# Differential attention: score matmuls on the 64 partitions of their own branch, interleaved with score matmuls of the other branch

**Profile.** One profiled execution on the slowest core, in us unless ns is written; L12 is line 12 of the kernel. 1 busy time (PEld: TensorE's weight loads), 2 busy tenths in 40 slices (PEclk: granted clock), 3 DMA queues, 4 the chain that ended last, 5 costly groups with the idle time before them and its releaser, 6 DMA issues. The chain is left out here.

```text
span 5167.6 us, 66394 instructions
## 1 busy us (share of the span) xinstructions
PE 4650.0 (90%) x22840; PEld 3275.8 (63%) x22840; DVE 2158.8 (42%) x4083; ACT 2097.5 (41%) x3141; POOL 1398.8 (27%) x729
## 2 busy tenths in 40 slices
PE   5888888889898885888888699999999999999999
PEld 4655555555565542333333488888888888888887
DVE  4554445445454434777777222222222222222222
ACT  2444444444444442444444333333333333333333
POOL 1111111111111102222221244444444444444443
PEclk9999999999999996888888899999999999999999
DMA  1000000000000004444342323224233333233322
GB/s 41 14 15 15 14 14 14 15 23 16 17 14 15 15 14 107 116 121 118 113 115 86 143 99 134 99 100 139 99 133 102 133 102 133 100 133 105 115 100 80
DMA packets 147700, 398.05 MB, mean 77 GB/s; under 512 B 21793, under 2 KB 47777, under 8 KB 147105
## 3 DMA queue, kind: packets, MB, share of 16 engines
q1 hardware_dynamic: 147488, 395.44, 23.7%
HBM read 298.36 MB, written 44.04 MB: 66 GB/s over the span
## 5 line engine op out<-in xcount | busy, mean ns | idle before, releaser
L1726 POOL TENSOR_TENSOR f_w_lo<-f_w_raw,f_w_hi 128x1536 fp32r<-128x1536 f32 x264 | 923.5, 3498 | 1318.9 <-ACT f_w_hi L1738 1318.9
L1775 DVE TENSOR_TENSOR f_h<-f_act_g,f_u 128x512 f32<-128x512 f32 x264 | 181.5, 687 | 1458.7 <-PE f_u L1803 1416.3
L428 ACT ACTIVATE d_probs<-d_e 128x512 f32<-128x512 f32 x768 | 447.9, 597 | 515.4 <-PE d_e L742 340.7
L565 DVE TENSOR_REDUCE d_mx<-d_m 128x2 f32<-128x256 f32 (+1 forms) x1024 | 548.5, 555 | 243.2 <-PE d_m L729 221.2
L722 PE MATMUL d_m<-d_k_st,d_q_st 128*128 128x256 f32 x2048 | 506.8, 334 | 78.7 <-DVE d_rot_s L557 37.9
L1749 ACT CAST f_h_hi<-f_h 128x512 fp32r<-128x512 f32 x264 | 163.8, 621 | 945.9 <-DVE f_h L1778 945.9
L1738 ACT CAST f_w_hi<-f_w_raw 128x1664 fp32r<-128x1664 f32 x264 | 419.5, 1589 | 233.8 <-PE f_y L1815 185.5
L722 PEld LDWEIGHTS d_m<-d_k_st,d_q_st 128*128 128x128 f32 x2048 | 341.2, 192 | 270.4 <-issue 104.8
L1232 ACT ACTIVATE c_probs<-c_e 128x512 f32<-128x512 f32 x512 | 290.8, 599 | 308.1 <-PE c_e L1554 300.7
L1815 PE MATMUL f_y<-f_w_hi,f_h_hi 128*128 128x512 f32 x1056 | 411.9, 390 | 0.6
L1314 DVE TENSOR_REDUCE c_mx<-c_m 128x1 f32<-128x512 f32 x512 | 331.6, 679 | 192.1 <-PE c_m L1505 190.7
(11 more groups left out here) (180 smaller groups left out, 7480.3 us busy)
## 6 DMA issues: line engine op xcount, KB each, us to landing
f_w_raw<-weights_in SPq DMA_DIRECT2D x264, 832.0 KB, 4.4
d_x_sb<-x_in SPq DMA_DIRECT2D x64, 256.0 KB, 3.0
c_q_st<-c_qh SPq DMA_DIRECT2D x128, 128.0 KB, 2.3
c_k_st<-c_kh SPq DMA_DIRECT2D x128, 128.0 KB, 3.0
x_scratch<-d_x_sb SPq DMA_DIRECT2D x32, 256.0 KB, 2.0
c_x_sb<-x_scratch SPq DMA_DIRECT2D x32, 256.0 KB, 2.8
c_ctx_sb<-context_in SPq DMA_DIRECT2D x32, 256.0 KB, 3.8
c_q_st<-c_ql SPq DMA_DIRECT2D x64, 128.0 KB, 2.3
```

Of the source, the lines that this page charges most:

```text
L428: a.activation(probs[:, k % PSLOTS, gi, :], e_ps[e % 2][:], ACT.Exp, scale=HD ** -0.5).then_inc(e_free[e % 2], 1)
L565: v.tensor_reduce(mx[:, t, :, hh], m_ps[slot][:].rearrange("p (b k) -> p b k", b=2)[:, :, 0:P * (t + 1)], AX_X, ALU.max).then_inc(m_free[s ...
L1726: g.tensor_tensor(w_lo[:, s, :], w_raw[:, s, 0:WN], w_hi[:, s, 0:WN].bitcast(F32), ALU.subtract).then_inc(w_ready, 1)
```

**Timings so far.**

- time, median of 3 runs: 5168.3 us (5166.22 to 5171.66)
- span of the profiled execution, the source of all rows: 5167.6 us
- TensorE matmul (PE) busy, whole span: 4650.0 us, 90%
- weight load (PEld) busy, whole span: 3275.8 us, 63%
- VectorE (DVE), ScalarE (ACT) busy: 2158.8 us, 2097.5 us
- of the 900 us from 100 to 1000 us: PE, PEld: 796.58 us, 535.05 us
- of the same 900 us: DVE, ACT: 446.60 us, 404.78 us
- granted TensorE clock in these 900 us: 0.96 of full speed

**Reference program.**

```python
q1, q2 = split(x @ wq.T); k1, k2 = split(x @ wk.T); v = x @ wv.T   # 32 query heads, 8 key heads, 16 wide; rope on q, k
s1 = einsum('bhqd,bhkd->bhqk', q1, k1) * scale + causal            # branch 0
s2 = einsum('bhqd,bhkd->bhqk', q2, k2) * scale + causal            # branch 1
aw = softmax(s1) - lam_full * softmax(s2)
attn = einsum('bhqk,bhkd->bhqd', aw, v) * (1 - LAMBDA_INIT)
x = x + attn @ wo.T
```

**Change tried.**

`k_st` loses its zero halves and its branch axis: one copy per tile moves the keys of both branches. Each score matmul reads only the 64 partitions of its branch. An `m` item is now one branch of two neighbouring heads (before: both branches of one head), and a table of branches fixes which branch each item has. `score_by_query` and `score_by_key` became generators that yield after each score matmul, and `together` steps two of them in turn: an `m` matmul, the `e` matmul, the second `m` matmul, the `e` item's mask (where it has one), the `m` item's mask. The `m` items left over behind `weigh_values` are issued as pairs in the same way.

```diff
+    BRANCHES = [[1] * 4 + [1] * 4 + [1, 0] + [0] * 4 + [1] + [1, 0] + [0] * 4 + [1, 0] + [0] * 4 + [1, 0] + [1] * 3,
+                [1] * 4 + [1] + [1, 0] + ([0] * 4 + [1] + [1, 0]) * 3 + [1] * 4]
+    ORDER = [[(br, *divmod(row[:k].count(br), NT)) for k, br in enumerate(row)] for row in BRANCHES]
...
-        k_st = sb("k_st", [P, 2, 2, GROUPS, S], F32R)
+        k_st = sb("k_st", [P, 2, GROUPS, S], F32R)
...
-            for br in range(2):
-                ins = copy(k_st[64 * br:64 * br + 64, par, br, 4 * j:4 * j + 4, t * P:t * P + P],
-                           t_ps[slot][64 * br:64 * br + 64, :].rearrange("p (h q) -> p h q", q=P))
-            ins.then_inc(t_free[slot], 1)
+            copy(k_st[:, par, 4 * j:4 * j + 4, t * P:t * P + P],
+                 t_ps[slot][:].rearrange("p (h q) -> p h q", q=P)).then_inc(t_free[slot], 1)
...
-                    hh, t = divmod(k, NT)
+                    br, pair, t = ORDER[half][k]
...
-                    v.tensor_reduce(mx[:, t, :, hh], m_ps[slot][:].rearrange("p (b k) -> p b k", b=2)[:, :, 0:P * (t + 1)],
+                    v.tensor_reduce(mx[:, t, br, 2 * pair:2 * pair + 2], m_ps[slot][:].rearrange("p (b k) -> p b k", b=2)[:, :, 0:P * (t + 1)],
...
-                for br in range(2):
-                    ins = mm(m_ps[slot][:, br * S:br * S + S], q_st[:, half, hh, t * P:t * P + P], k_st[:, par, br, g, :],
-                             start=(br == 0), stop=False, skip_group_check=True)
+                for i in range(2):
+                    ins = mm(m_ps[slot][:, i * S:i * S + S], q_st[64 * br:64 * br + 64, half, 2 * pair + i, t * P:t * P + P],
+                             k_st[64 * br:64 * br + 64, par, g, :], start=(i == 0), stop=False, skip_group_check=True)
...
+                    yield
...
-                ins = mm(e_ps[e % 2][:], k_st[:, s.par, br, half * HALF_G + gi, kt * P:kt * P + P],
-                         q_st[:, half, REP * gi:REP * gi + REP, qt * P:qt * P + P],
-                         start=True, stop=(kt != qt))
+                ins = mm(e_ps[e % 2][:], k_st[64 * br:64 * br + 64, s.par, half * HALF_G + gi, kt * P:kt * P + P],
+                         q_st[64 * br:64 * br + 64, half, REP * gi:REP * gi + REP, qt * P:qt * P + P],
+                         start=True, stop=(kt != qt), skip_group_check=True)
+                if kt != qt:
+                    ins.then_inc(e_full[e % 2], 1)
+                yield
                 if kt == qt:
...
-                    ins = mm(e_ps[e % 2][:], mask[:], idb[:].unsqueeze(1).to_broadcast([P, REP, P]),
-                             start=False, stop=True)
-                ins.then_inc(e_full[e % 2], 1)
+                    mm(e_ps[e % 2][:], mask[:], idb[:].unsqueeze(1).to_broadcast([P, REP, P]),
+                       start=False, stop=True, skip_group_check=True).then_inc(e_full[e % 2], 1)
+
+            def together(*works):
+                for _ in zip_longest(*works):
+                    pass
...
-                    if scores:
-                        scores.pop(0)()
+                    beside = [scores.pop(0)()] if scores else []
                     if s.cur and q < 5:
-                        score_by_key(s, half * 6 + q + 1, gi)
+                        beside.append(score_by_key(s, half * 6 + q + 1, gi))
+                    together(*beside)
...
-                if scores:
-                    scores.pop(0)()
+                if len(scores) % 2:
+                    together(scores.pop(0)())
                 if s.cur:
                     weigh_values(s, half * 6 + q)
-                for score in scores:
-                    score()
+                while scores:
+                    together(scores.pop(0)(), scores.pop(0)())
```

More of the change, by code:

```diff
@@ L23 @@
 from contextlib import ExitStack
+from itertools import zip_longest
 import concourse.bass as bass
@@ L378, in _ @@
             act.wait_ge(fills, 6)
-            act.wait_ge(fills_v, 3)
+            act.wait_ge(fills_v, 2)
             def split(s, which, n):
@@ L492, in _ @@
             v.tensor_copy(mask[:], raw_mask).then_inc(fills_v, 1)
-            v.memset(k_st[:].rearrange("p c a h s -> p (c a h s)").bitcast(F32), 0.0).then_inc(fills_v, 1)
             dve.wait_ge(w_hi_done, 3)
@@ L504, in _ @@
             dve.wait_ge(fills, 6)
-            dve.wait_ge(fills_v, 3)
+            dve.wait_ge(fills_v, 2)
             dve.nop().then_inc(xn_ready, NT)
@@ L665, in _ @@
             pe.wait_ge(fills, 6)
-            pe.wait_ge(fills_v, 3)
+            pe.wait_ge(fills_v, 2)
             def transposes(s, name, blocks, before=None):
@@ L715, in score_by_query @@
             def score_by_query(s, half, k, par):
-                hh, t = divmod(k, NT)
-                g = half * HALF_G + hh // REP
+                br, pair, t = ORDER[half][k]
+                g = half * HALF_G + 2 * pair // REP
                 slot, u = s.place("m", ("score", half, k))
                 pe.wait_ge(m_free[slot], u + 1)
-                for br in range(2):
-                    ins = mm(m_ps[slot][:, br * S:br * S + S], q_st[:, half, hh, t * P:t * P + P], k_st[:, par, br, g, :],
-                             start=(br == 0), stop=False, skip_group_check=True)
-                    if k == 0 and br == 0 and half == 1:
+                for i in range(2):
+                    ins = mm(m_ps[slot][:, i * S:i * S + S], q_st[64 * br:64 * br + 64, half, 2 * pair + i, t * P:t * P + P],
+                             k_st[64 * br:64 * br + 64, par, g, :], start=(i == 0), stop=False, skip_group_check=True)
+                    if k == 0 and i == 0 and half == 1:
                         ins.then_inc(q_used, 1)
-                    if k == 2 * HALF_H - 1 and br == 0 and half == 0:
+                    if k == 2 * HALF_H - 1 and i == 0 and half == 0:
                         ins.then_inc(split_used, 1)
+                    yield
                 diagonal = m_ps[slot][:].rearrange("p (b k) -> p b k", b=2)[:, :, t * P:t * P + P]
@@ L803, in step @@
                     for gi in range(HALF_G):
-                        score_by_key(s, 0, gi)
+                        together(score_by_key(s, 0, gi))
                 for q in range(6):
@@ L835, in step @@
                     for gi in range(HALF_G):
-                        score_by_key(s, 6, gi)
+                        together(score_by_key(s, 6, gi))
                 if s.nxt:
```

**Forecast.** TensorE was taken to set the pace in the differential attention. Beats cost 3.6 us a batch, late pairs and partnerless items about 2, the single copy returns about 1: near 4.5, 72 us over 16; predicted 5235 us, range 5100 to 5335.

**Effect.** Change in run time: +2.3%.

The changed kernel takes 5288.5 us (median of 4 runs, 5275.2 to 5297.0) against 5170.0 us before: ratio 1.0227, interval 1.0209 to 1.0245, so 118 us slower. The profiled execution is 106 us longer than that of before, and nearly all of the difference lies in the differential attention: the first layer-norm statistics of the next stage start at 2066.3 us instead of 1962.1 us, 104.2 us later.

What follows compares the result with a forecast made beforehand.

Steps and rivals of the forecast that it cites:

- A change of form at both ends of a beat: In every beat, entering the 64-partition form exposes one load of 0.19 us, and leaving it costs about 0.10 us.
- What concurrency gives: The e matmul streams beside the two m matmuls, saving 512 columns, 0.23 us a beat, in 36 beats of a batch.
- The net cost of a beat: 0.39 us paid against 0.23 and about 0.07 us gained: some 0.1 us more a beat, 3.6 us a batch.
- a second `m` load that outlasts the first matmul: In each beat the second m load (0.19 us) outlasts the first m matmul (0.12 us), costing another 0.1 us.
- overhead saved: In each beat, about 0.07 us of overhead is replaced, counted as a gain beside the 0.23 us of streaming.
- An opposite partner in all 36 beats: Every beat's e matmul streams beside its m matmuls on the other partition half, gaining 0.23 us in 36 beats a batch.
- Late pairs and items without a partner: Items without a partner pay both form changes for nothing; pairs of m items reach VectorE later: about 2 us a batch.
- One copy of the keys: The single copy of the keys gives back about 1 us a batch.
- The other side: Free form changes, concurrent loads and streams: masked beats fall to 0.60 us, about 5070 us; chance of faster 0.30.

**Why the prediction held, and where its sum was off.**

The prediction was slower, at 5235 us, because every beat (one `m` item and one `e` item issued together) goes from matmuls on 128 partitions into the form of 64 and out again, and this would cost more than score matmuls side by side give back. The kernel was slower, at 5288 us, inside the range; but the 72 us that the prediction summed are 118, and they are made of other parts. (5168 and 72 are 5240 us; the time that it named lies 5 us below its own sum.)

**The main cause: equal branches.** Two score matmuls run side by side here only where they are of different branches, on opposite halves of the partitions: these start together, and two of one branch 0.22 us apart. A batch has 36 beats and 8 pairs of left-over `m` items, and only 25 of these 44 are opposite, because the two rows of the branch table are used for the wrong halves of the heads. With the rows exchanged and nothing else changed, all 44 are opposite, and the kernel took 5213 us: 75 of the 118 us are gone. The second part is the new order of issue: in that order, with every score matmul on 128 partitions as before, the kernel took 5209 us, 38 us more than before. These two make up the result, but for some 5 us, which the intervals do not resolve.

**Form and concurrency come out nearly even.** With every item beside one of its own branch, so that no score matmul has a partner, the kernel took 5441 us, 232 us above the new order on 128 partitions (which has the changed kernel's branch table), a lower clock included. With all partners opposite it took 5213 us, 4 us above it. The kernel with 128 partitions also has the two copies of the keys back; TensorE's matmuls waited 15.7 us in 1500 us of its trace for them, some 20 us in all by this estimate. By that estimate the single copy hides a net cost of the form of about the same size.

**A change of form at both ends of a beat: right, and near in size.** The prediction counted 0.19 us for going in and 0.10 for going out. At 2.4 GHz a masked beat of equal branches takes 1.09 us, and the same order on 128 partitions 0.82 us; of the 0.27 us, 0.17 lie between the last mask and the next beat and 0.09 before the first mask, and the other steps differ by 0.02 us at most. The Trainium skill, "TensorEngine Tiling (Array Packing)", Key Properties, says that changing the tiling mode drains TensorE; the trace agrees, with these 0.17 and 0.09 us. With the masks on 64 partitions too, the next beat started 0.39 us after the first, against 0.86 us.

**What concurrency gives: right.** The prediction counted 0.23 us of streaming. A masked beat takes 0.86 us with opposite branches and 1.09 us with equal ones.

**The net cost of a beat: mis-sized.** The prediction paid 0.39 us and got back 0.30, about 0.1 us net in each of 36 beats. Measured is 0.86 us against 0.82, 0.04 net. Two terms do not show in the rows: 0.1 us for a second `m` load that outlasts the first matmul, and 0.07 us of overhead saved. With opposite branches the second `m` matmul starts 0.22 us after the first, and the masks begin 0.43 us after the first; with equal branches the step to it is 0.23 us, and 0.24 us on 128 partitions.

**An opposite partner in all 36 beats: the step that failed.** The sum took this from what the change does in words. The table, laid against the beats, gives 23, and the other 13 take about 0.23 us more, 1.09 us where they are masked. These 13, and 6 pairs at 0.67 instead of 0.44 us, are 4.4 us a batch, 70 us over 16 batches; exchanging the rows gave 75. That the total stayed inside the range is partly luck, two errors against each other: 0.1 instead of 0.04 us in 36 beats is 35 us too much, and the equal partners are 75 us that the sum did not have. With the terms as measured, 1.4 us for the beats, 2.4 for the order, 4.4 for the equal partners and 0.9 back for the single copy, an estimate comes to 7.3 us a batch, 117 us.

**Late pairs and items without a partner, 2 us a batch: right in size for the order.** The order alone costs 38 us, 2.4 a batch. 28 us of it are the pairs behind `weigh_values`: both reach VectorE at the end, and issuing them one after the other again took the kernel with the new order on 128 partitions from 5209 to 5180 us. What items without a partner cost was not measured by itself, and the exchanged rows were not run together with the left-over items one after the other.

**One copy of the keys, 1 us a batch back: not run by itself.** The waits of TensorE's matmuls for VectorE's copies were 11.9 us in 1500 us before, 0.9 us a batch, and they are no longer in the list after.

**The other side, 5070 us if changing the form were free: not seen where it was tried.** With the masks on 64 partitions too (queries are then masked in pairs, so the result differs) no form changes inside a beat, and the kernel took 5171 us, the time of before. Two beats then wait for two maxima on VectorE, which takes 1.02 us for both, and repeat every 1.63 us; the granted clock also fell to 0.92.

**What to carry to other kernels.**

Before counting on two matmuls side by side, lay the order of issue out item by item and count how many really have a partner on the other half of the partitions; a table indexed the wrong way round gives the right numbers and loses the gain. Count too how often matmuls of another shape come between: where every beat has one over all 128 partitions, two score matmuls side by side only paid for the changes of form here. And finishing two items together hands them late to the engine that reads them, which cost 28 us here with no matmul made longer.

**What the runs showed of the hardware.**

Matmuls on opposite halves of the partitions can start within 0.01 us of each other, and so can their loads; on the same half the next one starts 0.22 us later, though its load runs beside the matmul ahead of it. A load for 64 partitions takes 185 ns, one for 128 takes 191 ns. From score matmuls on 64 partitions to a mask on 128 the change cost 0.09 us, and from a mask back to 64 partitions 0.17 us.

The granted clock fell in a stretch in which TensorE did not wait: with all items of one branch it had been issuing without a wait from 1002.51 us on (a wait of 0.68 us stood before), and it ran at 1.2 GHz from 1005.10 us at the latest to 1008.91 us, where a beat took 1.90 us instead of 1.09. Which part of the 232 us this clock makes was not separated; an estimate from the beats at 2.4 GHz, 0.27 us in 36 beats of 16 batches, puts 156 us on the form.
